# Decoder layer with mixture of experts: row-tile attention, interleaved batches, slot lists from one-hot products

## What was changed

Scores are computed twice: once with queries on the partitions (`S`), from which DVE takes only row maxima, and once with keys on the partitions (`T`), whose exponentials go into the product with the values as they are. The maxima are turned and subtracted by a fourth matmul pass (`pick`, `maxT`). Each matmul has 32 rows, and the four heads of a group use four row tiles. The causal corner is zeroed by GpSimd; row sums come from matmuls with ones. The stacking DMAs are gone. The program is unrolled: a list of steps sorted by position and a table of shifts. Wv and Wo share one buffer and are reloaded from DRAM for each batch. Slot numbers are kept in SBUF, added up from products of one-hot rows and columns.

```diff
+def unit_order():
+    order = [(0, 0, g) for g in range(NC_)]
+    for b in range(B):
+        ahead = [(b + 1, 0, g) for g in range(NC_)] if b + 1 < B else []
+        order += [(b, 1, 0), (b, 1, 1)] + ahead + [(b, 1, 2), (b, 1, 3)]
+    return order
...
+PAIRS = 3
+Q_BLOCKS = (((3, 0, S),), ((2, 0, S - P), (0, S - P, P)), ((1, 0, 2 * P),))
+K_BLOCKS = (((0, 0, S),), ((1, 0, S - P), (3, S - P, P)), ((2, 0, 2 * P),))
...
 @block.tensor
+                elif kind == "S":
+                    both = [take_pair("S", n, i, h) for h in range(2)]
+                    banks = [both[j // 2][:, j % 2, :] for j in range(HG)]
+                    for qi, at, width in Q_BLOCKS[i]:
+                        for q_half, k_half in (("hi", "hi"), ("hi", "lo"), ("lo", "hi")):
+                            for j in range(HG):
+                                rows = slice(j * DH, (j + 1) * DH)
+                                nc.tensor.matmul(banks[j][:, at:at + width], part["q", q_half, n % 3][rows, qi * P:(qi + 1) * P],
+                                                 part["k", k_half, n % 3][rows, 0:width],
+                                                 start=(at == 0 and q_half == k_half), stop=False,
+                                                 skip_group_check=True, tile_position=(j * DH, 0))
...
+                elif kind == "T":
+                    for kb, at, width in K_BLOCKS[i]:
+                        for p in range(4):
+                            for j in range(HG):
+                                rows = slice(j * DH, (j + 1) * DH)
+                                cols = slice(kb * P, (kb + 1) * P)
+                                left_op = pick[rows, :] if p == 3 else part["k", ("hi", "hi", "lo")[p], n % 3][rows, cols]
+                                right_op = (maxT[n % 2] if p == 3 else part["q", ("hi", "lo", "hi")[p], n % 3])[rows, S - width:S]
+                                last = nc.tensor.matmul(banks[j][:, at:at + width], left_op, right_op, start=(at == 0 and p == 0), stop=(p == 3),
+                                                        skip_group_check=True, tile_position=(j * DH, 0))
...
-                elif kind == "probsT":
-                    qi = n // HG % NT
-                    pe.wait_ge(exped, b * (2 * HEADS) + (a * HEADS + n + 1 + PRIME))
-                    transposed(b, step, [probs[n % PROBS][:, kb * P:(kb + 1) * P] for kb in range(qi + 1)])
...
+                elif kind == "denom":
+                    for src, at, width in ((p0[n % 2], 0, S), (p13[n % 2], S - P, P), (p2, 0, 2 * P)):
+                        for j in range(HG):
+                            last = nc.tensor.matmul(bank[j * DH:(j + 1) * DH, S - width:S], ones[:, 0:DH], src[:, j, at:at + width],
+                                                    start=(width == S), stop=(width == 2 * P), skip_group_check=True, tile_position=(0, j * DH))
...
 @block.scalar
+                elif kind == "T":
+                    for h in range(2):
+                        act.wait_ge(t_filled, n * 6 + i * 2 + h + 1)
+                        act.activation(probs[i][n % 2][:, heads(h), :], pair_of("T", n, i, h)[:, :, 0:width], ACT.Exp,
+                                       scale=SCALE).then_inc(exped, 1)
-                    act.activation(probs[n % PROBS][:, 0:cols], s_bank[n % 4][:, 0:cols], ACT.Exp,
-                                   bias=neg_max[g % 2][:, qi, j:j + 1], scale=-1.0,
-                                   accum_out=denom[g % 2][:, qi, j:j + 1]).then_inc(exped, 1)
...
 @block.vector
+                elif kind == "S":
+                    for h in range(2):
+                        dve.wait_ge(s_filled, n * 6 + i * 2 + h + 1)
+                        for qi, at, width in Q_BLOCKS[i]:
+                            last = dve.tensor_reduce(neg_max[n % 2][:, qi, heads(h)], pair_of("S", n, i, h)[:, :, at:at + width], AX.X, ALU.max,
+                                                     negate=True)
+                        last.then_inc(s_read, 1)
-                    dve.tensor_tensor_reduce(s, s, mask[:, S - cols:S], -SCALE, first, ALU.add, ALU.min,
-                                             neg_max[g % 2][:, qi, j:j + 1]).then_inc(maxed, 1)
...
+                elif kind == "slot":
+                    dve.tensor_tensor(rows, counting[:, :].unsqueeze(1).to_broadcast([P, CHOICES, P]),
+                                      row8[:, t, first:first + CHOICES].unsqueeze(2).to_broadcast([P, CHOICES, P]), ALU.is_equal)
+                    for k in range(CHOICES):
+                        j = first + k
+                        last = dve.tensor_scalar(cols[:, k, :], counting[:, :], col8[:, t, j:j + 1], ids_all[:, n * NT + t:n * NT + t + 1],
+                                                 ALU.is_equal, ALU.mult)
...
 @block.gpsimd
-                for t in range(NT):
-                    for j in range(TOPK):
-                        pool.indirect_dma_start(
-                            table, bass.IndirectOffsetOnAxis(ap=slot8[:, t, j:j + 1], axis=0), ids[:, t:t + 1], None,
-                            bounds_check=SLOTS - 1, oob_is_err=False).then_inc(tokens_stored, 16)
```

More of the change, by code:

```diff
@@ L45 @@
 BIG = 3.0e38
[L46 to L87, removed]
@@ L90, in batch_steps @@
[L90 to L113, removed]
@@ L116 @@
[L116 to L125, removed]
@@ L128, in copies_first @@
[L128 to L147, removed]
@@ L151 @@
[L151 to L165, removed]
+UNITS = B * 2 * NC_
+WHOLE = 1.5 * 2 ** 23
@@ new lines, with split, unit, slot_start @@
+SLOT_PARTS = 8
+CHOICES = NT * TOPK // SLOT_PARTS
+SLOT = 12.0
+GAP = 24.0
+def unit_order():
[4 more added lines that the diff above has]
+    return order
+ORDER = unit_order()
+UNIT = {u: n for n, u in enumerate(ORDER)}
+def split(n):
+    return ORDER[n]
+def unit(b, a, g):
+    return UNIT[b, a, g]
+def slot_start(n):
+    return n * SLOT + (GAP if n >= NC_ else 0.0)
@@ new lines, with shift @@
+PER_UNIT = ("k", "q", "S", "T", "pv", "max", "turn", "sum", "out", "denom", "norm", "oT", "tail", "back", "divide")
+def shift(kind, n, i):
+    if kind in PER_UNIT:
+        b, a, g = split(n)
+        edge = [(kind, a, i, g, "b0")] if (a, b) == (0, 0) else [(kind, a, i, g, "bl")] if (a, b) == (1, B - 1) else []
+        keys = [(kind, a, i), (kind, a, i, g)] + edge
+    elif kind in ("w", "store_w"):
+        keys = [(kind, i)]
+    elif kind in ("slot", "collect"):
+        keys = [("slot", n), ("slot", n, i)]
+    else:
+        keys = [(kind, i), (kind, "*")] + ([(kind, i, "b0")] if n == 0 else []) + ([(kind, i, "bl")] if n == B - 1 else [])
+    return sum(SHIFT.get(key, 0.0) for key in keys)
@@ new lines, in timeline, with put @@
+def timeline():
+    at = []
+    def put(pos, kind, n, i=0):
+        at.append((pos + shift(kind, n, i), len(at), (kind, n, i)))
+    for i, pos in enumerate((-34.0, -33.0, -18.0, -8.5)):
+        put(pos, "w", i)
+    for b in range(B):
+        a0, a3 = slot_start(unit(b, 0, 0)), slot_start(unit(b, 0, NC_ - 1))
+        b0, b3 = slot_start(unit(b, 1, 0)), slot_start(unit(b, 1, NC_ - 1))
+        early = -40.0 if b == 0 else slot_start(unit(b - 1, 1, 0)) - 6.0
+        put(early + 0.5, "load_x", b)
+        put(early + 1.5, "xstat", b)
+        put(early + 4.5, "xnorm", b)
+        for c in range(NC_):
+            put(-32.0 + 3.0 * c if b == 0 else early + 8.0 + 3.0 * c, "xT", b, c)
+        for t in range(NT):
+            put(a0 + (1.6, 5.5, 9.5, 13.5)[t] if b == 0 else a0 - 3.0 + 4.0 * t, "v", b, t)
+        put(a0 + 3.0, "zero", b)
+        put(a0 + 16.0, "load_wo", b)
+        put(-39.0 if b == 0 else a0 + 26.0, "residual", b)
+        gap = a3 + SLOT
+        put(gap + 15.0, "load_ctx", b)
+        for p in range(2):
+            put(gap + 17.6 + 0.4 * p, "projA", b, p)
+            put(gap + 17.8 + 0.4 * p, "projB", b, p)
+        put(gap + 18.4, "norm1", b)
+        put(b0 + 3.5, "blocks", b)
+        for t in range(NT):
+            put(b0 + 6.0 + 2.0 * t, "suffix", b, t)
+        if b + 1 < B:
+            put(gap + 19.5, "load_wv", b + 1)
+        put(b3 + 32.0, "stat2", b)
+        put(b3 + 34.5, "norm2", b)
+        for t in range(NT):
+            put(b3 + 36.5 + 2.5 * t, "x2T", b, t)
+            put(b3 + 37.8 + 2.5 * t, "lg", b, t)
+        put(b3 + 48.8, "logits", b)
+        put(b3 + 52.8, "places", b)
+        for n in range(SLOT_PARTS):
+            put(b3 + 54.0 + (2.5 if b + 1 < B else 0.6) * n, "slot", b, n)
+            if b + 1 < B or n == SLOT_PARTS - 1:
+                put(b3 + 54.05 + (2.5 if b + 1 < B else 0.6) * n, "collect", b, n)
+    put(-8.0, "store_w", 0)
+    put(-7.9, "store_w", 1)
+    for u in range(UNITS):
+        b, a, g = split(u)
+        x = slot_start(u)
+        y = x + SLOT
+        if u == 0:
+            put(-17.0, "k", u)
+            put(-16.0, "q", u)
+        elif a == 1 and g == 0:
+            put(x - 2.0, "k", u)
+            put(x - 1.0, "q", u)
+        else:
+            put(x - 9.0, "k", u)
```

(188 more changed lines are left out.)

1117 lines of the change are left out of this document (606 added, 511 removed), and 66 rows, old and new, of the table SHIFT.

## The computation

```python
x = layernorm(x + self_attention(x))          # pre-norm, Wq Wk Wv Wo, causal, -inf above the diagonal
x = layernorm(x + masked_attention(x, ctx))   # no weights, k = v = ctx, scores above the diagonal are -10000
x = layernorm(x + moe(x))                     # 64 experts, top 8, capacity 256, width 192
# moe: probs = softmax(x @ router); topw, topi = top_k(probs, 8); topw /= topw.sum()
#      expert e gets its first 256 tokens; ye = (silu(xe @ gate) * (xe @ up)) @ down
#      out[token] += topw * ye
```

## Where the time went without the edit

| | |
|---|---|
| median of 3 runs | 1682.48 us (1680.35 to 1693.06) |
| profiled execution, its own time | 1686.17 us |
| its span | 1684.6 us, 30684 instructions |
| PE, DVE, ACT, POOL busy | 1280.7, 1009.1, 900.6, 702.0 us |
| granted clock, mean | 0.873 |
| load of the slot table, end of attention | starts at 1081.5 us |
| copies of turned probabilities | 111.2 us on ACT, 124.7 us on DVE |

### One profiled run, no edit

One profiled execution on the slowest core, in us unless ns is written; L12 is line 12 of the kernel. 1 busy time (PEld: TensorE's weight loads), 2 busy tenths in 40 slices (PEclk: granted clock), 3 DMA queues, 4 the chain that ended last, 5 costly groups with the idle time before them and its releaser, 6 DMA issues. The chain is left out here.

```text
span 1684.6 us, 30684 instructions
## 1 busy us (share of the span) xinstructions
PE 1280.7 (76%) x9288; PEld 1035.1 (61%) x9288; DVE 1009.1 (60%) x2404; ACT 900.6 (53%) x2070; POOL 702.0 (42%) x698
## 2 busy tenths in 40 slices
PE   5777787778777787777777761099999999999960
PEld 4565556555456565456665541098888888888850
DVE  4364576364676364675564762077777777777746
ACT  3363563463563463563562650077777777777740
POOL 2010321720321720321721323656767767777644
PEclk9799779798879788899899875599999999999985
DMA  7230413230413230413331211379999999999968
GB/s 228 64 96 16 120 39 103 67 98 11 117 42 106 63 94 16 116 42 109 82 85 32 74 28 53 102 215 273 275 280 281 281 278 277 274 274 284 278 129 299
DMA packets 117306, 240.07 MB, mean 143 GB/s; under 512 B 27152, under 2 KB 33040, under 8 KB 117136
## 3 DMA queue, kind: packets, MB, share of 16 engines
q1 hardware_dynamic: 79568, 156.63, 30.6%
q0 software_dynamic: 37568, 81.36, 20.4%
HBM read 134.95 MB, written 52.63 MB: 111 GB/s over the span
## 5 line engine op out<-in xcount | busy, mean ns | idle before, releaser
L823 ACT ACTIVATE probs<-s_bank,neg_max 128x384 f32<-128x384 f32 (+3 forms) x512 | 268.0, 526 | 173.5 <-DVE neg_max L932 166.7
L640 PE MATMUL ring<-ident,probs 128*128 128x128 f32 x1280 | 272.1, 322 | 113.9 <-ACT probs L823 112.0
L1141 POOL DMA_INDIRECT residual_sum<-y,slots x128 | 240.4, 1878 | 126.6 <-ACT y L1254 107.1
L640 PEld LDWEIGHTS ring<-ident,probs 128*128 128x128 f32 x1280 | 171.4, 159 | 175.3 <-issue 85.2
L691 PE MATMUL s_bank<-stack_k,stack_q 96*128 96x384 f32 (+3 forms) x512 | 227.9, 463 | 27.5 <-DMA stack_q<-part_q_lo 11.3
L1168 PE MATMUL ps_gu<-exT_hi,gu_hi 128*128 128x256 f32 x768 | 223.5, 291 | 0.0
L1168 PE MATMUL ps_gu<-exT_hi,gu_lo 128*128 128x256 f32 x768 | 218.2, 284 | 0.0
L1168 PE MATMUL ps_gu<-exT_lo,gu_hi 128*128 128x256 f32 x768 | 218.1, 284 | 0.0
L1282 DVE TENSOR_TENSOR gu_lo<-gu,gu_hi 128x1536 fp32r<-128x1536 f32 x64 | 112.5, 1758 | 173.8 <-ACT gu_hi L1217 173.8
L932 DVE CUSTOM_DVE_ANT_0 s_bank<-s_bank,mask,least 128x128 f32<-128x128 f32 (+3 forms) x256 | 137.6, 555 | 75.3 <-PE s_bank L691 73.0
L932 DVE CUSTOM_DVE_ANT_0 s_bank<-s_bank,mask 128x128 f32<-128x128 f32 (+3 forms) x256 | 123.8, 503 | 65.4 <-PE s_bank L691 53.4
(11 more groups left out here) (176 smaller groups left out, 2657.3 us busy)
## 6 DMA issues: line engine op xcount, KB each, us to landing
gu<-in_gate_up SPq DMA_DIRECT2D x64, 768.0 KB, 8.3
stack_q<-part_q_hi SPq DMA_DIRECT2D x256, 64.0 KB, 2.4
dn<-in_down SPq DMA_DIRECT2D x64, 256.0 KB, 4.1
stack_k<-part_k_hi SPq DMA_DIRECT2D x192, 64.0 KB
stack_k<-part_k_lo SPq DMA_DIRECT2D x128, 64.0 KB
dn<-in_down SPq DMA_DIRECT2D x64, 128.0 KB, 5.5
stack_q<-part_q_lo POOLq DMA_DIRECT2D x80, 64.0 KB, 2.3
xin<-in_x SPq DMA_DIRECT2D x4, 1024.0 KB, 5.6
```

The source lines that it names most:

```text
L640: last = nc.tensor.transpose(bank[:, P * i:P * (i + 1)], src, ident[:, :])
L823: act.activation(probs[n % PROBS][:, 0:cols], s_bank[n % 4][:, 0:cols], ACT.Exp, bias=neg_max[g % 2][:, qi, j:j + 1], scale=-1.0, accum_ou ...
L1141: pool.indirect_dma_start(acc[e % 2], bass.IndirectOffsetOnAxis(ap=slots[:, e, t:t + 1], axis=0), y[e % 2][:, t, :], None, compute_op=ALU. ...
```

## A guess before measuring

The step chain, with no engine full, bound the old attention phase. Forecast: 640 us of groups, 60 start and 45 tail make attention 745; with 603 for experts and end 1,348, shaded to 1,330 us, range 1,225 to 1,450.

## Timing with the edit

The edit saved 15.5% of the run time.

| | before | after |
|---|---|---|
| median | 1681.41 us (4 runs) | 1422.32 us (4 runs, 1418.14 to 1425.85) |
| ratio | | 0.845, 95% interval 0.840 to 0.850 |
| profiled execution, its own time | 1686.17 us | 1424.08 us |
| its span, instructions | 1684.6 us, 30684 | 1422.4 us, 27732 |
| first gather of the experts | 1083.7 us | 823.9 us |

What follows compares the result with a forecast made beforehand.

Steps and rivals of the forecast that it cites:

- the chain of steps was the bound: Attention before the change: no engine full; score-to-values steps, one head and row tile at a time, 32 us a group.
- The transposes, copies and single-head passes go, a second product comes: Attention: 272 us of transposes, their copies and single-head minima and exponentials go; a transposed score product of 112 matmuls comes.
- the 112 row-tiled matmuls: Second score product on PE: 16 us a group one by one, some 6 us if the four row tiles overlap.
- DVE's reductions: Row maxima in attention as 8 wide reductions, 6 to 7 us against 16 x 0.56.
- DVE as a whole: Attention: maxima, halves, sums, norms and a share of routing on DVE, 15 to 17 us a group.
- ACT, 11 us: ACT's work in the attention phase comes to 11 us a group.
- I estimate PE at 16 to 19 us a group: Attention: PE's work a group, with projections, values, column sums and turns, at 16 to 19 us.
- 20 us a group: Attention: time taken for each group, with PSUM pairs holding PE back at times; 640 us in all.
- Start: Beginning of the attention phase, with the first batch alone: 60 us.
- 45 us of tail: End of the attention phase, the last masked units and routing: 45 us.
- The next batch's units fill the gaps, I shade it to 1,330: Attention: the next batch's units fill gaps of norms and routing, so 1,348 us was lowered to 1,330.
- The strongest way to the other side: Attention: no row-tile overlap, PE 10 us more a group, mode changes 5; 35 us groups, about 1,790 us; slower: 0.04.

## Afterwards

### Why the prediction was right, and where it was 92 us short

**The main cause of the outcome.** PE hardly waits in the attention phase any more and has somewhat less to do. The experts began 260 us earlier; of these, 191 us are idle time of PE that is gone (305 to 114 us) and 69 us busy time (779 to 710 us). A middle batch went from 252.3 us (195.9 busy, 56.4 idle) to 182.2 us (170.1 busy, 12.1 idle). Two things carry this, and each is shown by a run that takes it alone away. With the score products on all 128 rows, so that no two overlap, the kernel took 1,765 us: 343 us more, and PE's busy time in a batch went from 170 to 258 us. With every step put back to its plain position (a table of shifts moves the steps of all engines from plain to fitted positions), the matmuls being the same, it took 1,760 us: 337 us more, and PE's idle time ahead of the experts went from 114 to 348 us. With either one missing the changed kernel is slower than the 1,682 us of the kernel before. The two worths can't be added, and no run shows what an order fitted in the same way would have given the old way of scoring. The slot lists give 28 us of the 259, at the very end: with the table in DRAM alone put back the kernel took 1,450 us.

**No engine was full before, and the chain of steps was the bound: right.** PE was idle 22% of a batch before and DVE 43%, and 29.4 of PE's 56.4 idle us were waits of the transposes for ACT's exponentials. After, DVE does nearly as much (136 for 143 us a batch) in 70 us less.

**The transposes, copies and single-head passes go, a second product comes: right, and well sized.** The prediction took 6 us a group for the 112 row-tiled matmuls, against 16 one by one. The 6 doesn't follow from the matmuls it compares with (408 in 17.2 us, 42 ns each, at 128 columns): at 42 ns it would be 4.7 us, and 11.8 us if the time grew with the columns, of which there are 320 here. So the size came out right partly by luck. Read from start to start in PE's timeline the two products of a group take 5.8 us: 3.3 for the transposed one (1.14 at 512 columns, 1.31 at 384 and 128, 0.84 at 256) and 2.5 for the first. DVE's reductions, 6 to 7 us forecast, took 195.1 / 32 = 6.1 us. DVE as a whole, 15 to 17 us, came to 136.4 / 8 = 17.1, and ACT, 11 us, to 85.0 / 8 = 10.6. The Trainium skill, in TensorEngine Tiling (Array Packing), section Tiling Modes, says that different tiles can load weights and multiply in parallel. The trace agrees: four matmuls of 32 rows and 512 columns in 0.23 to 0.34 us, against 0.92 to 1.02 us on all rows. The transposes and score matmuls of the kernel before took 11.1 us of busy PE a group, counted from each matmul's start to the next; the two products with their masks and the turned maxima take 7.4 us (8.6 us at plain positions, where the clock was nearly as low as before).

**"I estimate PE at 16 to 19 us a group" with projections, values, column sums and turns: the step that failed most.** It was stated without a sum. From the first transposed product to the last PE was busy 19.8 us a group (634 us for 32). Counted from each matmul's start to the next, the named parts come to 16.9 us, inside the estimate: score products 5.5, projections 5.2, values 2.5, column sums 1.7, transposes 2.0. What was put at nothing is another 2.9 us: the mask products 1.0, the sums of later rows of ctx 0.8, the slot products 0.7, the router's products and places 0.4. (In the middle batch it is 18.3 and 3.0 us.) The 1.9 us a group of idle PE lie inside the 1 to 4 us that "20 us a group" left for waits. That was luck: the prediction did not look at the order of the steps, and at plain positions the waits are several times that.

**20 us a group, 640 us for 32: 21.7 us, 695 us.** The first transposed product began at 61 us and the last one's final pass at 756 us. That is 55 of the 92 us. Start (60 forecast, 61 measured) and experts (603 forecast, 598.5 measured) were right.

**"45 us of tail": 67 us, from 756 to 824 us.** The prediction saw the bare scatters of the last batch go (it counted 31 us, their busy time; at 1.28 us from one to the next they took 41 us), but not that eight rounds of one-hots stand in their place (806.99 to 820 us on DVE, 1.6 us each) behind a routing chain at a granted clock of about 0.6. That is 22 us.

**"The next batch's units fill the gaps, I shade it to 1,330": not shown.** The shading took off 18 us. At plain positions the interleaved order took 1,760 us and the batches one after the other 1,752 us; at fitted positions the second wasn't run. An order that exists on paper fills no gap by itself.

**The strongest way to the other side (row tiles don't overlap, 35 us a group, 1,790 us)** was the right rival at nearly the right price: 263.4 / 8 = 32.9 us a group and 1,765 us when the overlap was taken away. With 96 of the 112 matmuls on all rows these took 16.1 us of PE a group, and the loss was 10 us a group in a middle batch, as the prediction's 10 us more of PE said; the further 5 us for changes of mode did not show, and the base was 22.8 us a group instead of 20. (By its own terms 35 us a group gives 1,828 us, not 1,790.) The prediction missed the second one of the same size. It took PE's waits as small beside its work and read nothing off the table of shifts; the order that table makes is worth 337 us against the plain one.

### What to carry to other kernels

When two engines hand PSUM banks to and fro, count PE's work as a sum over every kind of matmul, then ask separately what stands in its queue while a bank is drained: here taking away either the overlap or the fitted order cost more than 330 us, beyond the whole gain of 259 us. Doing a product twice can be cheaper than turning its result, if its rows fit a row tile and four run at once (here 7.4 for 11.1 us of PE a group, and the copies are gone). A unit order is not a schedule: compare orders only with the fine positions fitted to each.

### What the runs showed of the hardware

- Row tiles overlapped in both orders of the program that were tried. With the passes of one head issued back to back, matmuls 1, 5, 9 and 13 of a block still began within 0.04 us, ahead of the others, and the kernel took 1,430 us (one run) for 1,422. The Trainium skill, in TensorE: Matmul & The Clock Gate, section The mechanism, says that matmuls start and end in the program's order with no reordering. By the start times of this run, where the four heads' first passes all began before their second ones, the chip took them ahead; the measurement decides.
- Waits cost twice. The same 7,536 matmuls ahead of the experts took 810 us of busy PE at a granted clock of 0.86 with plain positions, where PE idled 348 us, and 710 us at 0.96 with the fitted order, where it idled 114 us. The two levels (1.2 and 2.4 GHz) show in PE's timeline of the run with plain positions, just after PE had mostly waited: passes and matmuls of 512 columns begin 0.43 us apart at a granted clock of 0.50, then 0.23 us apart at 1.00.

```profile
546.84 0.63 PE L869 MATMUL pair<-part_q_lo,part_k_hi 32*128 32x512 f32 x4
547.27 0.63 PE L869 MATMUL pair<-part_q_hi,part_k_lo 32*128 32x512 f32 x4
547.70 0.63 PE L869 MATMUL pair<-maxT,pick 32*128 32x512 f32 x4
...
551.15 0.39 PE L776 MATMUL misc<-xT_hi,w_hi_k 128*128 128x512 f32 x1
551.38 0.39 PE L776 MATMUL misc<-xT_lo,w_hi_k 128*128 128x512 f32 x1
```
